# The third tap of the two value groups goes over ScalarE and GpSimd, and every engine's loop gets a new order

## The chip, the cores and the metric

The kernel runs on all 8 cores of one Trainium2 chip. Each core works on a quarter batch's half sequence of its own, and nothing is exchanged between cores. The metric is the device time of the slowest core in microseconds (us). Five engines of a core work side by side, each through its own list of instructions in a fixed order: TensorE (PE, with its weight loads shown as PEld), VectorE (DVE), ScalarE (ACT), GpSimd (POOL) and the queue that starts transfers (SP). They wait for each other by semaphores only.

## What is computed

One layer: layer norm, a gated delta-rule attention with 16 key heads and 32 value heads (two value heads to a key head), times the silu of a mixture of experts. What matters here is the short causal convolution ahead of the attention, and the chain that uses it:

```python
mixed = hidden_states @ W_qkv
xp = jnp.pad(mixed, ((0, 0), (KC - 1, 0), (0, 0)))          # KC = 4 taps
conv = sum((xp[:, i:i + T, :] * conv_w[:, i] for i in range(KC)))
mixed = _silu(conv)
q, k, v = jnp.split(mixed, [key_dim, 2 * key_dim], axis=-1)
...
S = S * jnp.exp(gt)[..., None, None]                         # per step of the scan
kS = jnp.einsum('bhk,bhkv->bhv', kt, S)
S = S + bt[..., None, None] * kt[..., :, None] * (vt - kS)[..., None, :]
o = jnp.einsum('bhk,bhkv->bhv', qt, S)
```

The kernel does the scan by chunks of 128 tokens: per head it builds 128x128 triangular systems, inverts them, and carries a 128x256 state through four chunks.

## The kernel before

**A head and a step.** Every engine has a loop `for s in STEPS`. In step s an engine prepares head s (projection, convolution, the triangular matrices and their inverse), runs the scan of head s-1 (four chunks, one after the other), and finishes head s-2 (gate, transpose, output projection). The rest of the calls in a loop body are the mixture's matmuls in the first and the last steps. The order of the calls in a loop body is the order on that engine; it was written out by hand, call by call, and nothing reorders it.

**The convolution.** `project` (L464) leaves a group of channels of head s in PSUM: group 0 is q (256 tokens only), 1 is k, 2 and 3 are the two v groups. The order of the groups is 1, 0, 2, 3. ScalarE's `first_tap` (L880) copies the group scaled by the last tap's weight into `conv` in SBUF. VectorE's `taps` (L1272) then adds the three other taps, each a multiply by a weight and an add, with the shifted PSUM group and `conv` as inputs. ScalarE's `silu` (L895) follows, and `by_token` (L483) transposes. Groups 1 and 2 share PSUM bank 1, and group 3 shares bank 5 with `halves_x` (L566) and `project_z` (L635), so `project_z` waits until all taps of head s are done.

**The path of a step.** At its start ScalarE has, one behind the other: `take_join`, `exp_decay` with a table load, `first_tap` of group 0, `take_halves`, `squares` of head s-2 (L997), `squares_by_token` (L908), `first_tap` of group 2, `place` (L964). VectorE: `halves`, `taps` of group 2 (L1272), `b_of_head` twice (L1301, `bmat`), `new_state` (L1404), `diagonal_blocks` (L1320: four copies of 32x256 from `bmat` to `bq`, both in SBUF), `residual` of chunk 1 (L1387). TensorE's `solve` of chunk 1 (L601) needs that residual; then come ScalarE's `upd` (L978), `add_to_state` (L610), `project_z` (L635), the state reads, `spread_rows` (L512), the next `solve`, `project_out`, and the merges of small 32x32 matmuls (L520, L528).

**GpSimd** in a step: `output_norms` (L1642 to L1648; it waits for ScalarE's `squares`), `decays_by_beta` (L1576, `decay_b`), `gating` (L1657, `z<-z,o_r`, and L1661, `gated<-z,o`: both inputs of both lie in SBUF), `k_norms` (L1616), masks (L1580), `decays_upto` (L1559), `rows8` (L1592), `decayed_k` (L1609), `mask_scores` (L1565), `q_norms`.

**The SP queue** loads the weights of a head (`load_in`, `load_z`, `load_out`) and, in steps 1 to 8, `load_scales`: broadcasts of the experts' weights over the partitions. VectorE's `routed_hidden` (L1254) uses them.

Of the kernel before, what the change touches and what calls it, by code (L numbers as in the profile page):

```python
# [90 lines left out]
def layer_block(nc, dram, out):  # L91
# [21 lines left out]
    with ExitStack() as ctx:  # L113
# [46 lines left out]
        mixed = sb("mixed", [P, 2, T])  # L160
        q_sq, k_sq = sb("q_sq", [P, NO]), sb("k_sq", [P, NC_])
# [92 lines left out]
        kept_k = sem("kept_k")  # L254
        log_ps, zr_done = sem("log_ps"), sem("zr_done")
# [4 lines left out]
        X8 = 2 * R - 2  # L260
        PREP = 4
# [29 lines left out]
        def _(sp):  # L291
# [14 lines left out]
            def load_in(h):  # L306

                sp.wait_ge(proj_ps, counts(h - 1)(4))
                sp.wait_ge(tap_done, counts(h - 1)(12))
                sp.dma_start(w_in[h % 2][:, :], dram["w_in"][h]).then_inc(win_in[h % 2], 16)  # L310
# [26 lines left out]
            for s in STEPS:  # L337
                if s == 2:
                    load_scales(2)
                if live(s + 1) and s > -1:  # L340
                    load_in(s + 1)
                if s == 3:
                    load_scales(4)
                if live(s - 1):
                    load_z(s - 1)
                if s == 2:
                    load_scales(3)
                if live(s - 1):
                    load_out(s - 1)
                if s == 1:  # L350
                    store_routing()
                    load_scales(0)
                if s == 8:
                    load_scales(5)
                if s == 1:
                    load_scales(1)
# [6 lines left out]
        def _(pe):  # L363
# [79 lines left out]
            def project(h, j):  # L443
# [8 lines left out]
                if j == 2:  # L452

                    pe.wait_ge(tap_done, c(12) + 3)
# [13 lines left out]
            def by_token(h, j):  # L468
# [3 lines left out]
                if j == 0:  # L472
                    pe.wait_ge(tap_done, c(12) + 9)
# [154 lines left out]
            def project_z(h, i):  # L628

                if i == 0:  # L630
                    pe.wait_ge(wz_in[h % 2], 16 * (h // 2 + 1))
                    pe.wait_ge(tap_done, counts(h + 2)(12))
# [34 lines left out]
            for s in STEPS:  # L667
                if live(s - 2):
                    attend(s - 2, 3)
                if s == NK + 1:  # L670
                    down(1, 0)
                if live(s - 1):
                    halves_w(s - 1)
                if s == NK + 1:
                    down(1, 1)
                if live(s) and s > 0:
                    by_token(s, 1)
                if s == NK + 1:
                    down(1, 2)
                if s == 0:  # L680
                    hidden(7)
                    project(0, 3)
                if live(s) and s > 0:
                    project(s, 2)
                if live(s - 1):
                    halves_x(s - 1)
                if live(s) and s > 0:
                    k_products(s, 1)
                if s == NK + 1:
                    down(1, 3)  # L690
                if s == NK:
                    down(0, 3)
                if live(s - 1):
                    solve(s - 1, 0)
                if s == NK + 1:
                    down(1, 4)
                if live(s - 1):
                    add_to_state(s - 1, 0)
                if s == 0:
                    routing_rows()  # L700
                    hidden(8)
                    hidden(9)
                if s == NK:
                    down(0, 4)
                if s == 0:
                    hidden(10)
                if live(s) and s > 0:
                    project(s, 3)
                if live(s):
                    by_token(s, 0)  # L710
                if live(s - 1):
                    read_state(s - 1, 1)
                if live(s):
                    k_products(s, 0)
                if s == 0:
                    hidden(11)
                if live(s - 2):
                    gated_transpose(s - 2)
                if s == 0:
                    hidden(12)  # L720
                    hidden(13)
                if live(s):
                    by_token(s, 2)
                if live(s - 1):
                    solve(s - 1, 1)
                if s == NK:
                    down(0, 5)
# [4 lines left out]
                if s == NK + 1:  # L732
                    down(1, 5)
                if live(s):
                    spread_rows(s)
                if s == 0:
                    hidden(14)
                if live(s - 1):
# [10 lines left out]
                if s == -1:  # L749
                    transpose_x()  # L750
                if live(s):
                    merge_w(s, 0)
                if s == -1:
                    hidden(0)
# [4 lines left out]
                if s == -1:  # L759
                    hidden(1)  # L760
                if live(s):
                    merge_x(s, 0)
                if live(s + 1):
# [3 lines left out]
                if s == -1:  # L767
                    project(0, 0)
                if live(s):
                    by_token(s, 3)  # L770
                    merge_w(s, 1)
                if live(s + 1) and s > -1:
                    log_decays(s + 1, 0)
                if s == -1:
                    hidden(2)
                    log_decays(0, 0)
                    decay_sums()
                    hidden(3)
                    log_decays(0, 1)
                    hidden(4)  # L780
                    project(0, 2)
# [4 lines left out]
                if s == -1:  # L786
                    k_products(0, 1)
                    by_token(0, 1)
                    hidden(5)
# [4 lines left out]
                if s == -1:  # L794
                    hidden(6)
                if live(s):
                    join_w(s)
                if live(s + 1) and s > -1:
                    project(s + 1, 0)
                if s == NK - 1:  # L800
                    down(0, 2)
                if live(s):
                    join_x(s)

        @block.scalar
        def _(act):
# [75 lines left out]

            def silu(h, j):
# [870 lines left out]
```

## Time and profile before

| | us |
|---|---|
| three runs | 617.77, 611.10, 616.98 (median 616.98) |
| the profiled execution | 614.62 |
| its spans, cores 0 to 7 | 612.8, 608.0, 609.1, 600.9, 607.8, 602.4, 607.5, 608.4 |
| busy in the span of core 0 | PE 550.2, PEld 399.9, DVE 403.5, ACT 357.0, POOL 240.8 |
| mean granted clock of cores 0 to 7 | 0.979, 0.985, 0.986, 0.994, 0.985, 0.989, 0.983, 0.983 |

The profile shows the slowest core, core 0. Its time is the profiled execution's 614.62 us less 1.8 us ahead of the first and behind the last instruction. Step 1 begins at 75 us and step 16 at 576.5 us, so some 500 us of the span are 15 steps of about 32 to 38 us each. [...]

### The profile page before, as it was taken

What the parts mean: (1) busy time and instruction counts of PE and PEld (TensorE: products, weight loads), DVE (VectorE), ACT (ScalarE), POOL (GpSimd) and SP (SyncE); (2) the same over time, 40 slices, a digit from 0 to 9 for tenths busy, and PEclk for the clock granted to TensorE, in tenths of its full rate; (3) what the DMA queues carried; (4) which work ended last, traced back from release to release, by engine and by line L of the source; (5) the groups of instructions that cost most, each with busy time, mean ns of one, the idle gap of its engine ahead of it and who ended that gap; (6) DMA issues with size and microseconds to landing.
All of it is one profiled execution on the core that took longest, in us unless ns stands there. A gap on an engine that the chain in (4) does not pass through costs nothing.

```text
span 612.8 us, 20338 instructions; the slowest of 8 cores (600.9 to 612.8 us)
## 1 busy us (share of the span) xinstructions
PE 550.2 (90%) x7947; PEld 399.9 (65%) x7947; DVE 403.5 (66%) x1090; ACT 357.0 (58%) x1012; POOL 240.8 (39%) x376
## 2 busy tenths in 40 slices
PE   3999788888898999899888999999989999999986
PEld 2777556655667666676656666666667666766765
DVE  3766366783858686866748586868777676868321
ACT  1554545836576666667475766667584848585321
POOL 2023042531718181725416181716253443534302
PEclk9999889998999999998989999999999999999999
DMA  8902304050201010010502010010202020100000
GB/s 222 332 26 71 79 2 97 2 96 3 68 5 55 20 51 23 7 65 2 83 8 70 4 52 21 29 45 2 71 2 72 2 87 4 36 3 19 3 1 17
DMA packets 12466, 28.51 MB, mean 47 GB/s; under 512 B 1602, under 2 KB 5204, under 8 KB 11988
## 3 DMA queue, kind: packets, MB, share of 16 engines
q1 hardware_dynamic: 12372, 27.22, 16.2%
q8 instruction: 64, 1.05, 0.7%
q14 instruction: 30, 0.25, 0.1%
HBM read 26.94 MB, written 0.27 MB: 44 GB/s over the span
## 4 chain that ended last, share of the span: by engine, by line
PE 62%; DVE 16%; ACT 10%; issue 9%; POOL 1%; DMA 1%; ACTq 0%; SPq 0%; DVEq 0%; POOLq 0%
PE rps L464 14%; PE rps L423 5%; PE rps L578 4%; DVE conv L1272 4%; PE rps L610 3%; PE rps L501 3%; DVE x L1343 3%; DVE t L1340 3%; PE rps L635 3%; PE rps L436 3%; PE rps L558 3%; PE rps L601 3%; PE rps L528 3%; PE rps L483 3%; ACT upd L978 2%
## 5 line engine op out<-in xcount | busy, mean ns | idle before, releaser
L1272 DVE SCALAR_TENSOR_TENSOR conv<-rps,w_in,conv 128x509 f32<-128x509 f32 (+2 forms) x192 | 130.6, 680 | 29.7 <-ACT conv L880 25.1
L464 PE MATMUL rps<-xnT,w_in 128*128 128x512 f32 (+1 forms) x256 | 113.9, 570 | 0.0
L1642 POOL TENSOR_TENSOR o_t<-o_sq,q_mean 128x4 f32<-128x4 f32 x16 | 4.0, 249 | 179.5 <-ACT o_squares L997 179.5
L880 ACT ACTIVATE conv<-rps,w_in 128x512 f32<-128x512 f32 x64 | 40.8, 638 | 52.3 <-PE rps L464 51.9
L464 PEld LDWEIGHTS rps<-xnT,w_in 128*128 128x128 f32 x256 | 45.4, 196 | 27.0 <-issue 24.6
L610 PE MATMUL rps<-upd,kw 128*128 128x128 f32 x192 | 31.6, 287 | 21.8 <-ACT upd L978 21.8
L986 ACT ACTIVATE from_state<-rps,prep 128x128 f32<-128x128 f32 x64 | 20.1, 364 | 52.7 <-PE rps L582 51.7
L1565 POOL TENSOR_SCALAR_AFFINE_SELECT scores<-scores 128x512 f32<-128x512 f32 x16 | 10.2, 637 | 99.1 <-DVE scores L1310 99.1
L1576 POOL TENSOR_TENSOR decay_b<-decay,beta_k 128x512 f32<-128x512 f32 x32 | 32.6, 1042 | 31.7 <-DVE beta_k L1287 31.0
L1387 DVE SCALAR_TENSOR_TENSOR resid<-rps,prep,v 128x128 f32<-128x128 f32 x96 | 29.3, 346 | 23.9 <-PE rps L578 23.4
L610 PEld LDWEIGHTS rps<-upd,kw 128*128 128x128 f32 x192 | 26.3, 190 | 28.0 <-issue 27.2
L978 ACT ACTIVATE upd<-rps 128x256 f32<-128x256 f32 x64 | 24.6, 385 | 29.9 <-PE rps L601 29.9
L1374 DVE COPY invT<-rps 32x256 f32<-32x256 f32 x16 | 6.7, 417 | 52.1 <-PE rps L548 52.1
L528 PEld LDWEIGHTS rps<-xq,wq 32*32 32x32 f32 x2048 | 21.4, 106 | 24.0 <-issue 13.3
L928 ACT ACTIVATE v<-rps,k_norm 128x128 f32<-128x128 f32 x128 | 36.9, 390 | 0.0
L401 PE MATMUL rps<-g_upto,cst 128*128 128x512 f32 x64 | 36.3, 650 | 0.0
L635 PE MATMUL rps<-w_z,xnT 128*128 128x256 f32 x128 | 34.0, 388 | 2.4 <-issue 0.7
L601 PE MATMUL rps<-resid,inv 128*128 128x128 f32 x192 | 33.3, 297 | 1.4 <-DVE resid L1387 1.4
L520 PEld LDWEIGHTS rps<-xqT,bqs 32*32 32x32 f32 x2048 | 21.1, 106 | 18.0 <-issue 18.0
L520 PE MATMUL rps<-xqT,bqs 32*32 32x32 f32 x2048 | 24.3, 194 | 9.2 <-issue 4.5
L578 PE MATMUL rps<-state,qkT 128*128 128x256 f32 x96 | 31.9, 414 | 0.0
L601 PEld LDWEIGHTS rps<-resid,inv 128*128 128x128 f32 x192 | 25.5, 193 | 8.0 <-DVE resid L1387 7.3
(178 smaller groups left out, 1367.1 us busy)
## 6 DMA issues: line engine op xcount, KB each, us to landing
w_in<-in_w_in SPq DMA_DIRECT2D x16, 520.0 KB, 3.6
w_z<-in_w_z SPq DMA_DIRECT2D x16, 256.0 KB, 3.7
w_out<-in_w_out SPq DMA_DIRECT2D x16, 256.0 KB, 2.8
wd<-in_ffn_down SPq DMA_DIRECT2D x1, 2176.0 KB, 21.6
wg<-comb_rows SPq DMA_DIRECT2D x10, 128.0 KB, 7.2
wg<-in_ffn_gate SPq DMA_DIRECT2D x1, 1024.0 KB, 13.0
wu<-in_ffn_up SPq DMA_DIRECT2D x1, 1024.0 KB, 15.7
wg<-in_ffn_gate SPq DMA_DIRECT2D x1, 640.0 KB, 9.0
```

The costliest lines, as they stand in the source:

```text
L401: nc.tensor.matmul(ps[LOG_BANK[g]][:, :], cst[:, AFTER:AFTER + P], g_upto[:, g * NC_:(g + 1) * NC_, :].rearrange("p u t -> p (u t)"), star ...
L464: done = nc.tensor.matmul(ps[PROJ_BANK[j]][:, 0:T - t0], w_in[h % 2][:, k * 4 * P + j * P:k * 4 * P + (j + 1) * P], xnT[:, k, t0:T], start ...
L520: done = nc.tensor.matmul(ps[TRI][rows, u * Q:(u + 1) * Q], bqs[lv % 2][rows, u, :], xqT[h % 2][rows, u, :], start=True, stop=True)
L528: done = nc.tensor.matmul(ps[TRI][rows, (U + u) * Q:(U + u + 1) * Q], wq[rows, u, :], xq[h % 2][rows, u, :], start=True, stop=True)
L578: nc.tensor.matmul(ps[SCAN][:, 0:REP * P], qkT[h % 2][:, 1, cs], state[:, :], start=True, stop=True).then_inc(ks_ps, 1)
L601: done = nc.tensor.matmul(ps[SCAN][:, g * P:(g + 1) * P], inv[h % 2][:, g * NC_ + i, :], rhs, start=True, stop=True)
L610: done = nc.tensor.matmul(ps[SCAN][:, (REP + g) * P:(REP + g + 1) * P], kw[h % 2][:, g * NC_ + i, :], upd[:, g * P:(g + 1) * P], start=Tru ...
L635: done = nc.tensor.matmul(ps[Z_BANK][:, i * D:(i + 1) * D], xnT[:, k, T0 + i * C:T0 + (i + 1) * C], w_z[h % 2][:, k, :], start=(k == 0), s ...
L880: nc.scalar.activation(conv[:, j, span(j)], src, ACT.Copy, scale=w_in[h % 2][:, TAPS + j * KC + KC - 1:TAPS + (j + 1) * KC]).then_inc(conv ...
L928: done = nc.scalar.activation(v[h % 2][:, j * NC_ + i, :], ps[TOK_BANK[2 + j]][:, i * C:(i + 1) * C], ACT.Copy, scale=k_norm[:, i:i + 1])
L978: nc.scalar.activation(upd[:, :], ps[SCAN][:, 0:REP * P], ACT.Copy).then_inc(upd_done, 1)
L1272: nc.vector.scalar_tensor_tensor(dst, src, w_in[h % 2][:, k:k + 1], dst, ALU.mult, ALU.add).then_inc(tap_done, 1)
```

## The change

For the v groups (2 and 3) VectorE adds two taps instead of three. ScalarE's new `side_tap` copies the same PSUM group, scaled by the third tap's weight, into a new SBUF buffer `side`, and GpSimd's new `add_side` adds `side`, one token shifted, to `conv`. `silu` of a v group waits for that add, and whoever waited for the taps to free a PSUM bank now waits for `side_tap` too.

```diff
+        side = sb("side", [P, 2, T])
+        TAPPED = (0, 3, 6, 8, 10)
...
+            def side_tap(h, j):
+
+                c, k = counts(h), TAPS + j * KC + KC - 2
+                act.wait_ge(side_done, c(2) - 3 + j)
+                act.wait_ge(proj_ps, c(4) + j + 1)
+                nc.scalar.activation(side[:, j - 2, 0:T - 1], ps[PROJ_BANK[j]][:, 0:T - 1], ACT.Copy, scale=w_in[h % 2][:, k:k + 1]).then_inc(side_kept, 1)
+
...
-                act.wait_ge(tap_done, c(12) + 3 * ORDER.index(j) + 3)
+                if j < 2:
+                    act.wait_ge(tap_done, c(TAPPED[-1]) + TAPPED[ORDER.index(j) + 1])
+                else:
+                    act.wait_ge(side_done, c(2) + j - 1)
...
-                for t in range(KC - 1):
+                for t in range(TAPPED[i + 1] - TAPPED[i]):
...
                         dve.wait_ge(conv0_done, c(4) + i + 1)
+                        if j >= 2:
+                            dve.wait_ge(side_kept, c(2) + j - 1)
...
+            def add_side(h, j):
+
+                c = counts(h)
+                pool.wait_ge(side_kept, c(2) + j - 1)
+                pool.wait_ge(tap_done, c(TAPPED[-1]) + TAPPED[j + 1])
+                nc.gpsimd.tensor_tensor(conv[:, j, 1:T], conv[:, j, 1:T], side[:, j - 2, 0:T - 1], ALU.add).then_inc(side_done, 1)
```

All five loop bodies are written in a new order. On SP the last three parts of `load_scales` stand one step earlier or directly behind the others. The order at three places follows.

GpSimd, from `output_norms` of head s-1 to the first mask of head s. Before:

```order
L1642 TENSOR_TENSOR o_t<-o_sq,q_mean 128x4
L1644 TENSOR_TENSOR o_t<-o_t,eps 128x4
L1646 TENSOR_TENSOR o_n<-o_t,mhalf 128x4
L1648 TENSOR_TENSOR o_r<-o_n,q_scale 128x4
L1576 TENSOR_TENSOR decay_b<-decay,beta_k 128x512 x2
L1657 TENSOR_TENSOR z<-z,o_r 128x512
L1661 TENSOR_TENSOR gated<-z,o 128x512
L1616 TENSOR_TENSOR k_norm<-k_t,half 128x4
L1580 TENSOR_TENSOR bqs<-bq,cst 128x256
L1559 AFFINE_SELECT g_upto<-g_all 128x1024
```

GpSimd at the same place of the changed kernel:

```order
L1662 TENSOR_TENSOR o_t<-o_sq,q_mean 128x4
L1664 TENSOR_TENSOR o_t<-o_t,eps 128x4
L1666 TENSOR_TENSOR o_n<-o_t,mhalf 128x4
L1668 TENSOR_TENSOR o_r<-o_n,q_scale 128x4
L1578 AFFINE_SELECT scores<-scores 128x512
L1589 TENSOR_TENSOR decay_b<-decay,beta_k 128x512 x2
L1572 AFFINE_SELECT g_upto<-g_all 128x1024
L1677 TENSOR_TENSOR z<-z,o_r 128x512
L1681 TENSOR_TENSOR gated<-z,o 128x512
L1593 TENSOR_TENSOR bq<-bq,cst 128x256
L1630 TENSOR_TENSOR conv<-conv,side 128x511
```

`mask_scores` and `decays_upto` have moved ahead of `gating`; the masks, `k_norms` and the new add (L1630) stand behind it.

ScalarE at the start of a step, from `take_halves` to the first `upd`. Before:

```order
L969 ACTIVATE wh<-rps 64x512
L997 ACTIVATE o_squares,o_sq<-o 128x128 x2
L908 ACTIVATE conv,k_sq<-rps 128x128 x4
L880 ACTIVATE conv<-rps,w_in 128x512
L964 ACTIVATE inv<-xq 32x8x32 x2
L978 ACTIVATE upd<-rps 128x256
```

ScalarE there in the changed kernel:

```order
L979 ACTIVATE wh<-rps 64x512
L1007 ACTIVATE o_squares,o_sq<-o 128x128 x2
L918 ACTIVATE conv,k_sq<-rps 128x128 x4
L974 ACTIVATE inv<-xq 32x8x32 x2
L888 ACTIVATE side<-rps,w_in 128x511
L880 ACTIVATE conv<-rps,w_in 128x512
L988 ACTIVATE upd<-rps 128x256
```

`first_tap` of group 2 now has `place` (L974) and the new `side_tap` (L888) ahead of it.

TensorE from `solve` of chunk 0 to `project_out`. Before:

```order
L601 MATMUL rps<-v,inv 128x128 x2
L610 MATMUL rps<-upd,kw 128x128 x2
L464 MATMUL rps<-xnT,w_in 128x512 x2
L483 MATMUL rps<-cst,qkT 128x128 x2
L578 MATMUL rps<-state,qkT 128x256
L501 MATMUL rps<-qkT 128x128 x2
L648 MATMUL rps<-cst,gated 128x128 x4
L483 MATMUL rps<-cst,mixed 128x128 x4
L601 MATMUL rps<-resid,inv 128x128 x2
L610 MATMUL rps<-upd,kw 128x128 x2
L635 MATMUL rps<-w_z,xnT 128x256 x2
```

TensorE there in the changed kernel:

```order
L603 MATMUL rps<-v,inv 128x128 x2
L465 MATMUL rps<-xnT,w_in 128x512 x2
L612 MATMUL rps<-upd,kw 128x128 x2
L503 MATMUL rps<-qkT 128x128 x2
L580 MATMUL rps<-state,qkT 128x256
L603 MATMUL rps<-resid,inv 128x128 x2
L651 MATMUL rps<-cst,gated 128x128 x4
L485 MATMUL rps<-cst,qkT 128x128 x2
L612 MATMUL rps<-upd,kw 128x128 x2
L638 MATMUL rps<-w_z,xnT 128x256 x2
```

`project` of group 3 now stands between the first solve and its `add_to_state`; the transposes of `gated` and of group 0 stand between the second solve and its `add_to_state`; and `by_token` of group 2 (L485 on `mixed`) has gone behind `spread_rows`. From the merges (L522) to the end of a step the order is as before.

## Rows read from the trace of the kernel before

**Rows 1.** Chain of work that ended last, share of the span by engine

```profile
PE 62%; DVE 16%; ACT 10%; issue 9%; POOL 1%; DMA 1%; ACTq 0%; SPq 0%; DVEq 0%; POOLq 0%
```

**Rows 2.** Windows by step: from:to, us, busy per engine (instructions), granted clock, DMA

```profile
245.50:278.25 32.75, 30.14 (x477) 21.29 (x475) 24.37 (x63) 21.24 (x61) 15.44 (x23) 1.00 0.11 35
...
447.17:479.41 32.24, 30.35 (x482) 21.78 (x483) 23.34 (x63) 21.27 (x62) 14.74 (x23) 1.00 0.11 35
```

**Rows 3.** Timeline of PE, a clean step: start, us, line, [idle before <-releaser]

```profile
457.94 0.61 PE L483 MATMUL rps<-cst,mixed 128*128 128x128 f32 x4
458.38 0.61 PE L601 MATMUL rps<-resid,inv 128*128 128x128 f32 x4
459.69 0.68 PE L610 MATMUL rps<-upd,kw 128*128 128x128 f32 x4 [0.69 <-ACT upd L978]
460.51 1.10 PE L635 MATMUL rps<-w_z,xnT 128*128 128x256 f32 x4
...
467.37 0.74 PE L520 MATMUL rps<-xqT,bqs 32*32 32x32 f32 x64
```

**Rows 4.** Timeline of ACT, start of the same step

```profile
451.02 0.70 ACT L880 ACTIVATE conv<-rps,w_in 128x512 f32<-128x512 f32 x1
451.59 0.84 ACT L964 ACTIVATE inv<-xq 32x256 f32<-32x256 f32 x2
```

**Rows 5.** Timeline of DVE, the same step

```profile
452.58 2.30 DVE L1272 SCALAR_TENSOR_TENSOR conv<-rps,w_in,conv 128x509 f32<-128x509 f32 x3
454.80 1.28 DVE L1301 TENSOR_TENSOR bmat<-rps,decay_b 128x512 f32<-128x512 f32 x2
...
456.32 1.22 DVE L1320 COPY bq<-bmat 32x256 f32<-32x256 f32 x4
457.58 0.61 DVE L1387 SCALAR_TENSOR_TENSOR resid<-rps,prep,v 128x128 f32<-128x128 f32 x2
```

**Rows 6.** Timeline of POOL, the same step

```profile
450.14 0.20 POOL L1642 TENSOR_TENSOR o_t<-o_sq,q_mean 128x4 f32<-128x4 f32 x1 [10.24 <-ACT o_squares L997]
...
452.03 2.04 POOL L1576 TENSOR_TENSOR decay_b<-decay,beta_k 128x512 f32<-128x512 f32 x2
454.03 1.04 POOL L1657 TENSOR_TENSOR z<-z,o_r 128x512 f32<-128x512 f32 x1
...
456.38 1.21 POOL L1616 TENSOR_TENSOR k_norm<-k_t,half 128x4 f32<-128x4 f32 x1
...
458.38 1.09 POOL L1559 TENSOR_SCALAR_AFFINE_SELECT g_upto<-g_all 128x1024 f32<-128x1024 f32 x1
...
469.86 0.64 POOL L1565 TENSOR_SCALAR_AFFINE_SELECT scores<-scores 128x512 f32<-128x512 f32 x1 [6.19 <-DVE scores L1310]
```

**Rows 7.** Timelines of DVE and POOL in the step of 245.50, and startup's k_norm

```profile
254.14 1.88 DVE L1320 COPY bq<-bmat 32x256 f32<-32x256 f32 x4
...
253.65 1.27 POOL L1661 TENSOR_TENSOR gated<-z,o 128x512 f32<-128x512 f32 x1
...
39.48 1.01 POOL L1616 TENSOR_TENSOR k_norm<-k_t,half 128x4 f32<-128x4 f32 x1
```

**Rows 8.** VectorE's diagonal copies and routed products, ns min/median/max; POOL beside the longest

```profile
L1320 DVE COPY bq<-bmat x64: 271/284/927, 43.3 to 554.1; 32x256 f32<-32x256 f32 x64
...
L1254 DVE TENSOR_TENSOR wu<-wu,wg x6: 681/932/1602, 133.9 to 337.3; 128x768 f32<-128x768 f32 x5, 128x512 f32<-128x512 f32 x1
...
295.33 0.83 POOL L1609 TENSOR_TENSOR kw<-kw,wsuf_b 128x384 f32<-128x384 f32 x1 [0.17 <-POOL kw L1609]
```

**Rows 9.** PE timeline and a window around an idle time; the broadcasts' DMA issues

```profile
310.20 0.74 PE L528 MATMUL rps<-xq,wq 32*32 32x32 f32 x36 [2.24 <-issue]
...
310.00:314.00 4.00, 3.80 (x60) 2.25 (x61) 0.87 (x2) 1.72 (x5) 0.00 (x0) 0.57 0.01 4
...
wg<-comb_rows SPq DMA_DIRECT2D x10, 128.0 KB, 7.2
```

**Rows 10.** Timeline of PE at the end, ahead of the last head's first solve

```profile
579.41 2.51 PE L436 MATMUL rps<-wd,wu 128*128 128x256 f32 x6
```

More of the change, by code:

```diff
@@ L337, in _ @@
             for s in STEPS:
[L338 to L349, printed above, removed]
+                if live(s) and s > 0:
+                    load_in(s)
                 if s == 1:
@@ L667, in _ @@
             for s in STEPS:
[L668 to L673, printed above, removed]
+                if s == 0:
+                    hidden(5)
+                    k_products(0, 1)
                 if s == NK + 1:
                     down(1, 1)
+                    down(1, 2)
+                if s == 0:
+                    hidden(6)
+                    hidden(7)
                 if live(s) and s > 0:
                     by_token(s, 1)
[L678 to L683, printed above, removed]
                     project(s, 2)
@@ L686, in _ @@
                     halves_x(s - 1)
+                if s == NK + 1:
+                    down(1, 3)
                 if live(s) and s > 0:
                     k_products(s, 1)
[L689 to L692, printed above, removed]
+                if s == 0:
+                    hidden(8)
                 if live(s - 1):
                     solve(s - 1, 0)
+                if live(s) and s > 0:
+                    project(s, 3)
                 if s == NK + 1:
@@ L705, in _ @@
                 if s == 0:
-                    hidden(10)
-                if live(s) and s > 0:
-                    project(s, 3)
+                    hidden(11)
+                    routing_rows()
+                    hidden(12)
+                    hidden(13)
+                if live(s - 1):
+                    solve(s - 1, 1)
+                if live(s - 2):
+                    gated_transpose(s - 2)
                 if live(s):
                     by_token(s, 0)
[L711 to L727, printed above, removed]
                 if live(s - 1):
@@ L1043, in _ @@
                 if s == 0:
-                    hidden_gate(7)
+                    squares_by_token(0, 1)
+                if live(s) and s > 0:
+                    side_tap(s, 2)
+                    first_tap(s, 2)
                 if live(s - 1):
                     take_updates(s - 1, 0)
-                if s == 0:
-                    hidden_gate(8)
-                    hidden_gate(9)
-                    silu(0, 0)
                 if live(s) and s > 0:
@@ L1054, in _ @@
                     first_tap(s, 3)
-                if live(s) and s > 0:
-                    silu(s, 2)
+                if s == 0:
+                    hidden_gate(6)
+                if live(s):
+                    side_tap(s, 3)
+                if s == 0:
+                    hidden_gate(7)
+                if live(s - 1):
+                    take_updates(s - 1, 1)
+                if s == 0:
+                    hidden_gate(8)
+                if live(s - 2):
+                    take_transposes(s - 2)
+                if s == 0:
+                    hidden_gate(9)
+                if s == NK + 1:
+                    mixture_gate()
                 if s == 0:
```

307 lines of the change are left out of this document (160 added, 147 removed).

## Prediction

> **What bounds the kernel now.** I read the chain of waits first: TensorE holds 62% of the chain that ended last, VectorE 16%, ScalarE 10% and GpSimd 1% [rows 1]. So I look for idle time of TensorE, and ask of every other engine only what makes TensorE wait. The windows by step come next: the clean step from 447.17 takes 32.24 us at clock 1.00, with TensorE busy for 30.35 [rows 2]. At most 1.9 us of a clean step can be had by covering waits. TensorE's timeline shows where they are: 0.69 ahead of `add_to_state` of chunk 1, about as much ahead of the first `add_to_state`, and a wait ahead of `project_z`, which starts 0.82 after the add [rows 3]. VectorE is busy 23.3 of the 32.2 us, ScalarE 21.3, GpSimd 14.7 [rows 2]: none of them is full. They matter by order alone.
>
> The narrow place is the start of a step. There VectorE runs taps of group 2, `bmat`, `new_state`, four diagonal copies and the residual of chunk 1, one behind the other, with no gap worth the name from 452.58 to 458.19 [rows 5], and TensorE's second solve starts at 458.38 [rows 3], as soon as that residual is there. Before the change TensorE fills the time until then with transposes, so this chain just fits.
>
> **Fewer taps.** Three taps take 2.30 us [rows 5], 0.77 each. VectorE loses two of them in a step, 1.53 us. ScalarE gains two scaled copies of about 0.7, by `first_tap` of the same shape [rows 4]; it has 11 us of idle time in a step. GpSimd gains two adds with two full inputs in SBUF. `gated` is the nearest row, 1.27 [rows 7], so 2.5 us of 17.5 idle ones. All three lie off TensorE's path by their busy time. `silu` of a v group comes after the add, but its transposes now stand far later. I cost these at nothing; without that cover each late add would cost up to its 1.27.
>
> **ScalarE's order.** `first_tap` of group 2 started at 451.02 and `place` took 0.84 behind it [rows 4]. Now `place` and `side_tap` go first, so `first_tap` ends about 453.1, and the two taps (1.53) about 454.6 instead of 454.8. On the path the tap that was taken away buys 0.2 us, not 0.77. `bmat` then ends at about 455.9. The first `add_to_state` now stands behind `project` of group 3 and ends near 455.7 to 455.9, so `new_state` can't go earlier either, and the diagonal copies become ready at 456.1, against 456.32 before [rows 5].
>
> **GpSimd's order.** This is the term that decides. The engine starts at 450.14 on ScalarE's `squares`, reaches `decay_b` at 452.03 (2.04 us), `z` at 454.03 (1.04), then `gated` (1.27) [rows 6, 7]. Before the change `gated` was over by 456.4, just as the diagonal copies began at 456.32. Now `mask_scores` (0.64) and `decays_upto` (1.09) [rows 6] stand ahead of `gating`: `decay_b` ends at 452.03 + 0.64 + 2.04 = 454.7, `g_upto` at 455.8, `z` runs from 455.8 to 456.8, and `gated` from 456.9 to 458.1. The diagonal copies want to run from 456.1 to 457.3. So `gating` falls on top of them.
>
> What that costs is seen in one step of before. At 254.14 the same four copies took 1.88 instead of 1.22, while `gated` ran from 253.65 to 254.92 [rows 7], and the longest copy took 927 ns against a median of 284 [rows 8]: it stood until `gated` was over. That step took 32.75 instead of 32.24 [rows 2]. The routed product shows the same thing from the other side, 1602 ns beside GpSimd's `kw` against a median of 932 [rows 8].
>
> Whether the lock also changes hands between two copies is the next question. `k_norm` was issued at 456.38, among the copies, and took 1.21 [rows 6] against 1.01 with nothing beside it [rows 7]. So it got in after one copy and not after all four (1.22). By this I let copy 1 wait for `z` until 456.8, `gated` enter behind it, and copies 2 to 4 wait until 458.2. They end at about 459.0, the residual starts there instead of at 457.58, and the second solve at 459.8 instead of 458.38 [rows 3, 5]: +1.42. [...]
>
> **From that solve to the first merge.** `project_z` no longer waits for the taps: it followed the add by 0.82, and a start right behind it takes 0.45, which gives back 0.37 [rows 3]. The transposes of group 2, 0.44 from their start to the next row's [rows 3], now stand behind that solve: +0.44. The wait of 0.15 ahead of the first merge goes. The merge at 467.37 [rows 3] is thus 1.42 - 0.37 + 0.44 - 0.15 = 1.34 us late. Behind the merges TensorE's order is as before, so that the step is 1.34 longer: 33.6. The collision needs `gating` of head s-2 and a prepared head, so it can occur in steps 2 to 15, which makes 14 x 1.34 = +18.8.
>
> **Clock.** With the transposes gone from ahead of it, TensorE has nothing from about 457.0 to 459.8, so it idles 2.8 us. [...] Where waits on other engines follow, a slow clock costs less. The bounds are 0 and 1.6 a step; I take 1.0 in ten of the fourteen steps: +10.
>
> **Start, end, fetches.** At the end `down(0, 3)`, 2.51 [rows 10], leaves the way of the last head's first solve: -1.5, with bounds 0 and -2.5. Startup is in a new order, with no row for it: nothing, with bounds of 2.24 either way, the longest stall of the rows. The `load_scales` broadcasts (10 issues, median 7.2 us to land [rows 9]) stand elsewhere on SP by up to one step. A stall moved is worth at most those 2.24 twice, either way; I take nothing.
>
> **Sum.** 614.6 (profiled execution; the median of the three runs is 617.0, 0.4% above) + 18.8 + 10 - 1.5 = 641.9. I predict 642.
>
> **Rivals.**
> (a) The collision without the clock: TensorE's idle time is filled in part or the clock stays. 614.6 + 18.8 - 1.5 = 632. The row at 310 speaks against it, a single price and a shorter idle time; for it speaks that no step here has had such idle time so regularly.
> (b) The copies keep the lock once they have it. They wait for `z` until 456.8, run 1.22 and end at 458.0; the second solve is 0.45 late and the step 0.45 - 0.37 + 0.44 - 0.15 = 0.37 longer: 614.6 + 5.2 - 1.5 = 618, no change. The `k_norm` row speaks against it, though its excess is only 0.20.
> (c) No collision, so faster. GpSimd's chain hangs on when ScalarE's `squares` end at the start of a step. If it runs 2 us earlier, `gated` is over when the copies start at 456.1; if it runs 1.6 us later, `z` (455.8) starts only when they are done. Then the second solve comes 0.23 earlier than before and each step gains 0.23 + 0.37 - 0.44 + 0.15 = 0.31: 15 steps, 4.7 us, and 614.6 - 4.7 - 1.5 = 608. The waits ahead of the adds and of `project_z`, which go in any case, speak for it. The `o_t` row [rows 6], which the `squares` release, speaks against it: what ScalarE has ahead of them is as before. A partial shift ends between (c) and (a).
> (d) Something of the start, the broadcasts or the new adds of GpSimd beside `substitute` costs 0.5 a step, as in the step of 32.75 [rows 2], on top of (b): some 625.
>
> **How the numbers follow.** Chances: forecast 0.40, (a) 0.20, (b) 0.14, (c) 0.18, (d) 0.08. A measurement of this kernel can tell about 1%, 6 us, from no change. Slower by more than that (over 623) holds the forecast, (a) and most of (d): 0.66. Within it lie (b) and a little of (c) and (d): 0.14. Faster holds (c) and what of (b) falls lower: 0.20. The forecast's own range is 632 (no fall) to 657 (1.6 in all 14 steps, and startup's 2.24). For 8 in 10 the range must take in (b) and the upper part of (c): 609 to 657.
>
> **What would show it.** Right: copies of L1336 (the diagonal copies' new line) whose longest takes over 1 us in every step from 2 on, `z` and `gated` beside them, an idle time of TensorE of 2 to 3 us ahead of the second solve released by the residual, steps of 33.6 us or, with the clock down, nearer 34.5. The waits of `project_z` and of the first two adds are gone. Wrong: copies that stay at 0.28, then (c); copies late by one instruction and then back to back, then (b); idle time with clock 1.00 behind it, then (a). The forecast stands or falls with the place of `gated` against the copies, which I put together from durations of one step to about 0.3 us.

## The result and the profile after

| | us |
|---|---|
| before, median of 4 runs (the three listed ahead and 614.42) | 615.7 (611.1 to 617.8) |
| changed kernel, median of 4 runs | 650.05 (646.2 to 661.2) |
| ratio, 95% interval | 1.055 (1.046 to 1.064) |
| forecast | 642 (609 to 657) |

The change makes the kernel 5.5% slower. The time lies in the range, 8 us above the forecast. In some executions the cores of one die, or of both, ran at a lower clock (the kernel before in one of 667.33 us at 0.83 to 0.84 on cores 0 to 3 and 0.98 to 1.00 on the others, e10_best in one of 662.85 us at 0.82 to 0.83 on all eight); the ratios, here and below, leave these out (here the one of 661.2, with 0.92 on cores 2 and 3), the medians and ranges do not.

The profile of the changed kernel is that of its slowest core, core 7 (span 648.3 us in an execution of 649.97). The chain that ended last, by engine, answers to [rows 1]:

```profile
PE 40%; DVE 26%; ACT 16%; issue 12%; POOL 4%; DMA 1%; DVEq 0%; ACTq 0%; POOLq 0%; SPq 0%
```

TensorE has lost 22 points of the chain, VectorE has gained 10. What TensorE waited for (total us, times, longest), in the changed kernel:

```profile
PE rps L603 <- DVE resid L1403: 34.7, 17, 2.9
PE rps L522 <- DVE xqT L1370: 12.6, 14, 1.1
...
PE rps L612 <- ACT upd L988: 1.9, 4, 0.6
```

and in the kernel before:

```profile
PE rps L610 <- ACT upd L978: 21.8, 32, 1.1
...
PE rps L520 <- DVE xqT L1354: 3.0, 4, 1.3
...
PE rps L601 <- DVE resid L1387: 1.4, 4, 0.4
```

The waits ahead of the adds have gone, as the new order meant them to: 21.8 us became 1.9. In their place stands the residual ahead of the second solve, 1.4 us before and 34.7 now. The first merge (L522) waits for `xqT` as well, 12.6 instead of 3.0.

A step of the changed kernel, first VectorE (start, us):

```profile
480.11 1.28 DVE L1317 TENSOR_TENSOR bmat<-rps,decay_b 128x512 f32<-128x512 f32 x2
481.30 0.41 DVE L1420 COPY state<-rps 128x256 f32<-128x256 f32 x1
481.63 2.60 DVE L1336 COPY bq<-bmat 32x256 f32<-32x256 f32 x4
484.27 0.61 DVE L1403 SCALAR_TENSOR_TENSOR resid<-rps,prep,v 128x128 f32<-128x128 f32 x2
```

then GpSimd beside it:

```profile
477.42 0.64 POOL L1578 TENSOR_SCALAR_AFFINE_SELECT scores<-scores 128x512 f32<-128x512 f32 x1
478.02 2.04 POOL L1589 TENSOR_TENSOR decay_b<-decay,beta_k 128x512 f32<-128x512 f32 x2
480.01 1.09 POOL L1572 TENSOR_SCALAR_AFFINE_SELECT g_upto<-g_all 128x1024 f32<-128x1024 f32 x1
481.07 1.04 POOL L1677 TENSOR_TENSOR z<-z,o_r 128x512 f32<-128x512 f32 x1
482.19 1.26 POOL L1681 TENSOR_TENSOR gated<-z,o 128x512 f32<-128x512 f32 x1
```

and TensorE:

```profile
481.86 0.67 PE L580 MATMUL rps<-state,qkT 128*128 128x256 f32 x2
484.93 0.71 PE L603 MATMUL rps<-resid,inv 128*128 128x128 f32 x4 [2.40 <-DVE resid L1403]
...
486.29 0.68 PE L612 MATMUL rps<-upd,kw 128*128 128x128 f32 x4
486.81 1.03 PE L638 MATMUL rps<-w_z,xnT 128*128 128x256 f32 x4
...
494.17 0.74 PE L522 MATMUL rps<-xqT,bqs 32*32 32x32 f32 x64 [0.34 <-DVE xqT L1370]
```

The copies come due while `z` runs, and `gated` follows among them. They take 2.60 us where they took 1.22 [rows 5], and the residual starts 2.97 behind `new_state`'s start instead of 1.59 (455.99 to 457.58). TensorE idles for 2.40. One by one they take 0.62 (behind `z`), 1.31 (behind `gated`), 0.28 and 0.29. Over the whole run the longest copy is 1315 ns, the median 290.

The windows from one step's copies to the next (from:to, us, busy of PE, PEld, DVE, ACT, POOL, granted clock, DMA), answering to [rows 2]:

```profile
481.63:515.20 33.57, 30.48 (x484) 21.77 (x484) 24.04 (x62) 22.41 (x64) 17.17 (x26) 1.00 0.11 34
446.20:481.63 35.43, 31.77 (x484) 23.34 (x484) 24.52 (x61) 22.42 (x64) 16.91 (x26) 0.95 0.10 32
409.51:446.20 36.69, 32.94 (x484) 24.35 (x484) 24.68 (x61) 22.41 (x64) 16.89 (x26) 0.91 0.10 31
```

Where the clock stays, a step takes 33.57. That is rare: of the 13 steps between 121.34 and 587.40, 11 show a clock of 0.95 or 0.91 and take 35 us or more. Two things are thus added to a step: 1.3 us behind the late copies, and, in the two slower steps shown, 1.9 and 3.1 us where the clock falls behind the idle time.

### The profile page after: what moved, and what is told of

It is laid out like the page before. It is cut to its first block, busy times and chain, and to the rows that moved or that the text cites. A ratio compares the mean times of both kernels' runs of the same rounds, so it can differ in the third digit from the quotient of the medians.

```text
span 648.3 us, 20485 instructions; the slowest of 8 cores (638.3 to 648.3 us)
## 1 busy us (share of the span) xinstructions
PE 566.0 (87%) x7947; PEld 419.3 (65%) x7947; DVE 414.5 (64%) x1058; ACT 375.9 (58%) x1045; POOL 276.2 (43%) x408
## 4 chain that ended last, share of the span: by engine, by line
PE 40%; DVE 26%; ACT 16%; issue 12%; POOL 4%; DMA 1%; DVEq 0%; ACTq 0%; POOLq 0%; SPq 0%
PE rps L465 7%; DVE conv L1288 5%; DVE x L1359 5%; POOL decay_b L1589 4%; DVE bq L1336 4%; PE rps L424 4%; PE rps L638 3%; PE rps L603 3%; PE rps L580 3%; PE rps L612 3%; DVE t L1356 3%; PE rps L437 3%; DVE resid L1403 2%; PE rps L522 2%; ACT conv L918 2%
## 5 line engine op out<-in xcount | busy, mean ns | idle before, releaser
L1288 DVE SCALAR_TENSOR_TENSOR conv<-rps,w_in,conv 128x509 f32<-128x509 f32 (+3 forms) x160 | 106.8, 668 | 38.9 <-ACT conv L880 35.3
L465 PE MATMUL rps<-xnT,w_in 128*128 128x512 f32 (+1 forms) x256 | 110.8, 556 | 1.9 <-DVE conv L1288 1.0
L603 PE MATMUL rps<-resid,inv 128*128 128x128 f32 x192 | 37.5, 325 | 34.7 <-DVE resid L1403 34.7
L603 PEld LDWEIGHTS rps<-resid,inv 128*128 128x128 f32 x192 | 29.0, 217 | 42.2 <-DVE resid L1403 41.5
L1630 POOL TENSOR_TENSOR conv<-conv,side 128x511 f32<-128x511 f32 x32 | 40.6, 1269 | 0.0
L612 PEld LDWEIGHTS rps<-upd,kw 128*128 128x128 f32 x192 | 32.9, 226 | 11.3 <-issue 10.5
L638 PE MATMUL rps<-w_z,xnT 128*128 128x256 f32 x128 | 39.4, 438 | 0.0
L522 PE MATMUL rps<-xqT,bqs 32*32 32x32 f32 x2048 | 24.4, 195 | 16.8 <-DVE xqT L1370 12.6
L1336 DVE COPY bq<-bmat 32x256 f32<-32x256 f32 x64 | 36.7, 574 | 1.5
L522 PEld LDWEIGHTS rps<-xqT,bqs 32*32 32x32 f32 x2048 | 21.2, 106 | 25.6 <-issue 24.2
L1015 ACT ACTIVATE z<-rps 128x512 f32<-128x512 f32 x16 | 9.6, 597 | 48.4 <-PE rps L638 48.4
L612 PE MATMUL rps<-upd,kw 128*128 128x128 f32 x192 | 35.2, 314 | 1.9 <-ACT upd L988 1.9
```

The costliest lines, as they stand in the source:

```text
L465: done = nc.tensor.matmul(ps[PROJ_BANK[j]][:, 0:T - t0], w_in[h % 2][:, k * 4 * P + j * P:k * 4 * P + (j + 1) * P], xnT[:, k, t0:T], start ...
L522: done = nc.tensor.matmul(ps[TRI][rows, u * Q:(u + 1) * Q], bqs[lv % 2][rows, u, :], xqT[h % 2][rows, u, :], start=True, stop=True)
L603: done = nc.tensor.matmul(ps[SCAN][:, g * P:(g + 1) * P], inv[h % 2][:, g * NC_ + i, :], rhs, start=True, stop=True)
L612: done = nc.tensor.matmul(ps[SCAN][:, (REP + g) * P:(REP + g + 1) * P], kw[h % 2][:, g * NC_ + i, :], upd[:, g * P:(g + 1) * P], start=Tru ...
L638: done = nc.tensor.matmul(ps[Z_BANK][:, i * D:(i + 1) * D], xnT[:, k, T0 + i * C:T0 + (i + 1) * C], w_z[h % 2][:, k, :], start=(k == 0), s ...
L1288: nc.vector.scalar_tensor_tensor(dst, src, w_in[h % 2][:, k:k + 1], dst, ALU.mult, ALU.add).then_inc(tap_done, 1)
```

## The experiments

In this table a clean step is one from copies to copies with nothing else in it; times are in us, the last column is the median, and the ratios below are to runs of the kernel before made beside each experiment. The clock column counts, of the 13 steps from the third set of copies on, those below 1.00. In the changed kernel, e1_hoist, e2_hoist_mask and e3_hoist_upto each counted step falls within 5 us of its copies' start, that is, behind the second solve. In the other kernels the falls come 14 to 25 us behind the copies, at other idle times (in e12_hoist_sp two of the three).

| kernel | idle ahead of the second solve | steps below 1.00 | clean step | us |
|---|---|---|---|---|
| before | 0 | 3 | 32.24 | 615.7 |
| changed | 2.40 | 11 | 33.57 | 650.05 |
| e1_hoist | 1.16 | 1 | 32.12 | 614.94 |
| e3_hoist_upto | 1.68 | 5 | 32.63 | 635.64 |
| e2_hoist_mask | 1.98 | 8 | 33.1 | 638.96 |
| e8_fill2 | 0.68 | 1 | 33.36 | 631.48 |
| e4_fill | 0 | 1 | 34.43 | 642.13 |
| e7_before_late | 0.27 | 1 | 33.44 | 631.52 |
| e9_three_hoist | 1.02 | 1 | 32.84 | 628.32 |
| e10_best | 0.51 | 1 | 31.74 | 617.43 |
| e11_best_sp | 0.51 | 2 | 31.74 | 614.36 |
| e12_hoist_sp | 1.16 | 3 | 32.12 | 619.45 |

**Gating early again (e1_hoist).** Only GpSimd's loop of the changed kernel is edited:

```diff
                 if live(s + 1):
                     decays_by_beta(s + 1, 0)
                     decays_by_beta(s + 1, 1)
-                if live(s + 2):
-                    decays_upto(s + 2)
                 if live(s - 1):
                     gating(s - 1)
...
+                if live(s + 1):
+                    mask_scores(s + 1)
+                if live(s + 2):
+                    decays_upto(s + 2)
                 if live(s):
                     output_norms(s)
-                if live(s + 1):
-                    mask_scores(s + 1)
```

> The changed kernel with only GpSimd's order altered: decays_upto and mask_scores go ahead of output_norms, into the time in which GpSimd waits for ScalarE's squares, so that gating follows decays_by_beta at once. Theory (collision of gating with the diagonal copies, and the clock that falls behind it): gated ends 1.7 us earlier, about 0.2 us behind the start of the copies; the four copies take 1.2 to 1.5 us instead of 2.60, the wait ahead of the second solve shrinks from 2.4 to about 1.2 us, the clock stays at 1.00 and a clean step takes about 32.1 us: 605 to 620 us in all. Rival (the cost lies in the new order of the other engines, or in the side tap's adds): the copies get shorter but the time stays over 635 us.

Measured: 614.94 us, ratio to before 1.001 (0.997 to 1.005). All 34 us are gone with the place of two GpSimd operations. GpSimd and VectorE in a step of it:

```profile
482.51 1.04 POOL L1677 TENSOR_TENSOR z<-z,o_r 128x512 f32<-128x512 f32 x1
483.62 1.27 POOL L1681 TENSOR_TENSOR gated<-z,o 128x512 f32<-128x512 f32 x1
```

```profile
484.63 1.36 DVE L1336 COPY bq<-bmat 32x256 f32<-32x256 f32 x4
486.03 0.61 DVE L1403 SCALAR_TENSOR_TENSOR resid<-rps,prep,v 128x128 f32<-128x128 f32 x2
```

`gated` ends 0.26 behind the copies' start and they take 1.36. The step is 32.12 us at clock 1.00, the 32.1 that was expected:

```profile
484.63:516.75 32.12, 30.49 (x484) 21.77 (x484) 22.48 (x61) 22.44 (x64) 17.15 (x26) 1.00 0.15 43
```

So neither the side taps nor the new order of the other four engines causes the loss: together they come to nothing once `gating` is early.

**Half of it (e2_hoist_mask, e3_hoist_upto).** The same edit with only `mask_scores` (0.64) or only `decays_upto` (1.09) moved.

> The changed kernel with only mask_scores (0.64 us) ahead of output_norms; decays_upto stays between decays_by_beta and gating. Theory: gated now starts at about the same time as the copies and gets in first, so that they wait until its end and then run back to back; its end is 0.6 us earlier, but copy 1 no longer slips in ahead of it, so that the residual gains only 0.1 to 0.3 us of the 1.25 that are lost: 640 to 650 us, nearly as slow as the changed kernel. Rival (cost in proportion to how late gating is): a third of the loss comes back, 636 to 640 us.

> The changed kernel with only decays_upto (1.09 us) ahead of output_norms; mask_scores stays behind it. Theory: gated ends about 1.1 us earlier than in the changed kernel, 0.7 us behind the copies' start, has the port when they come, and they take 0.75 + 1.2 = 1.95 us; the second solve's wait is about 1.75 us; steps of 32.7 us where the clock stays, 622 to 632 us. Between the first experiment (614.9) and the one with mask_scores alone (639.0).

Measured: 638.96 (ratio 1.038, 1.027 to 1.048) and 635.64 (1.032, 1.021 to 1.042). Both came out otherwise than the theories had them: 638.96 lies in the range of the first run's rival, where the cost goes by how late `gating` is, and 635.64 above the second's 622 to 632. In the first, VectorE's copies and GpSimd's `gated` came due within 0.04 us of each other:

```profile
474.53 2.19 DVE L1336 COPY bq<-bmat 32x256 f32<-32x256 f32 x4
476.75 0.61 DVE L1403 SCALAR_TENSOR_TENSOR resid<-rps,prep,v 128x128 f32<-128x128 f32 x2
```

```profile
474.57 1.36 POOL L1681 TENSOR_TENSOR gated<-z,o 128x512 f32<-128x512 f32 x1
```

The copies came first, one of them got through (`gated` took 1.36 instead of 1.27), and the other three waited. The four took 2.19, 0.41 less than in the changed kernel, where I had expected 0.1 to 0.3. By these rows it counted which of the two came due first, one instruction at a time: 0.04 us of lead let one copy through (0.27), then came `gated`, and the copy behind it took 1.25.

In the second the copies did as expected (1.88, expected 1.95) and the clean step too (32.63, expected 32.7), but the time did not: I had taken about 1.75 us of idle time to leave the clock alone in most steps, an estimate of mine. Two steps of that run (windows as above):

```profile
504.15:536.78 32.63, 30.49 (x484) 21.77 (x484) 22.99 (x61) 22.41 (x64) 17.10 (x26) 1.00 0.14 42
...
436.04:471.53 35.49, 31.68 (x484) 23.33 (x484) 24.68 (x62) 22.42 (x64) 16.97 (x26) 0.95 0.10 32
```

Both had 1.68 us idle ahead of the second solve. Five of the 13 steps went the second way and took at least 2.9 us longer. An idle time of this length made the fall possible here, not certain.

**TensorE kept at work (e4_fill, e8_fill2).** The changed kernel, with extra matmuls in the idle time, four calls and then two:

```diff
+            def filler(h, n):
+                pe.wait_ge(x32_done, counts(h)(3))
+                for _ in range(n):
+                    nc.tensor.matmul(ps[GT_BANK][:, :], ident, xnT[:, 0, :], start=True, stop=True)
...
+                if live(s) and live(s - 2):
+                    filler(s, 4)          # e8_fill2: 2
                 if live(s - 1):
                     solve(s - 1, 1)
```

> The changed kernel with four more matmuls of 128x512 (about 1.9 us, results never read, in a bank that is written afresh by the transposes of gated) on TensorE ahead of the second solve, in the time in which it waits for the residual. GpSimd and VectorE are untouched, so the copies still take 2.60 us. Theory (a good part of the loss is the clock): the clock stays at 1.00 behind the solve, every step takes 33.6 us as the best ones do, 630 to 638 us in all. Rival (the loss is the wait alone): no gain, 648 to 655 us.

> The changed kernel with half as much extra work ahead of the second solve as in the run before this one of that kind: each 128x512 call is two matmuls of about 0.45 us there, so four calls were 3.6 us and pushed the solve about 0.9 us past its residual (34.4 us a step at clock 1.00). Two calls are 1.8 us, inside the 2.4 us of idle time. Theory (the loss is the collision plus the clock): copies 2.60, clock 1.00, every step 33.6 us, 626 to 634 us in all, so that the difference to the changed kernel's 650 is the price of the clock. Rival (the earlier gain had another cause, the clock costs less): 640 us or more.

Measured: 642.13 (ratio 1.042, 1.034 to 1.050) and 631.48 (1.025, 1.018 to 1.032). The four calls were 3.6 us and not the 1.9 that I had worked out, since each is two matmuls of about 0.45:

```profile
473.06 3.60 PE L590 MATMUL rps<-xnT,cst 128*128 128x512 f32 x8
476.50 0.61 PE L609 MATMUL rps<-resid,inv 128*128 128x128 f32 x4
```

They pushed the solve 0.9 us past its residual, so that a clean step took 34.43 and the time lies between the two expected ranges. Two calls fit. A step of that run, the copies still at 2.60:

```profile
364.22:397.57 33.35, 32.20 (x488) 22.52 (x488) 23.71 (x61) 22.43 (x64) 17.10 (x26) 1.00 0.11 34
```

TensorE does more and the kernel is 18.6 us faster than the changed one (650.05 - 631.48). Most of this is the price of the clock. A clean step is also 0.21 shorter (33.36 against 33.57), as the product `xq` ahead of the first merge takes 0.76 there and not 0.97 (492.58 in the changed kernel), which in 13 steps makes 2.7 us; about 16 are left for the clock. The rest, 631.5 against 615.7, is the collision's, net of what the other changes give and take.

**GpSimd's order in the kernel before (e7_before_late).** The mirror of the first experiment: in the kernel before, `mask_scores` goes behind `output_norms` and `decays_upto` between `decays_by_beta` and `gating`.

```diff
-                if live(s + 1):
-                    decays_upto(s + 1)
...
+                    q_norms(s)
+                if live(s - 1):
+                    output_norms(s - 1)
+                if live(s):
                     mask_scores(s)
-                    q_norms(s)
-                if live(s - 1):
-                    output_norms(s - 1)
                 if live(s + 1):
                     decays_by_beta(s + 1, 0)
                     decays_by_beta(s + 1, 1)
+                if live(s + 2):
+                    decays_upto(s + 2)
                 if live(s - 1):
                     gating(s - 1)
```

> The kernel before with only GpSimd's order altered as in the change: mask_scores and decays_upto between output_norms and gating; three taps on VectorE, every other engine as before. Theory: the copies collide with gating as in the changed kernel and take 2.4 to 2.7 us, the second solve comes 1.4 us later, but TensorE has the transposes ahead of it and idles less than 1.5 us, so that the clock stays: about 33.6 us a clean step, 628 to 640 us. Rival (the collision only matters with the new order of the others): within 1% of before, 611 to 622 us.

Measured: 631.52, ratio 1.027 (1.019 to 1.035). The copies take 2.44, and TensorE in a step of it:

```profile
472.56 0.63 PE L648 MATMUL rps<-cst,gated 128*128 128x128 f32 x4 [0.45 <-POOL gated L1661]
473.03 0.60 PE L483 MATMUL rps<-cst,mixed 128*128 128x128 f32 x4
473.90 0.71 PE L601 MATMUL rps<-resid,inv 128*128 128x128 f32 x4 [0.27 <-DVE resid L1387]
```

The delay comes in two pieces, with transposes between them, and the clock stays at 1.00:

```profile
437.32:470.76 33.44, 30.80 (x483) 21.86 (x482) 24.55 (x63) 21.36 (x61) 14.49 (x24) 1.00 0.11 34
```

So GpSimd's order alone, in a kernel without side taps, brings the 2.7% that the collision costs, and by these rows the old order of TensorE keeps it from the other half.

**What the side taps are worth (e9_three_hoist).** The first experiment's kernel with three taps on VectorE again: `side_tap`, `add_side` and the waits on them removed, `TAPPED = (0, 3, 6, 9, 12)`.

> The first experiment's kernel (gating early) without the side taps: three taps on VectorE for both v groups again, no side_tap, no add_side; every loop in the new order. It tells what the side taps are worth in that order. By the rows of the first experiment: without side_tap the first tap of group 2 ends 0.7 us earlier on ScalarE and VectorE's third tap adds 0.77, so that the residual moves by about 0.1 us; the taps of group 3 end about 0.8 later and project_z waits for them: 0.5 to 0.9 us a step, 32.7 to 33.0, 620 to 628 us. Rival (the side taps are worth nothing, project_z has slack): within 1% of the first experiment, 609 to 619 us.

Measured: 628.32, ratio 1.019 (1.011 to 1.027), 13.4 us more than with the side taps (some 11 by the two ratios). TensorE and VectorE of a step:

```profile
465.54 1.10 PE L635 MATMUL rps<-w_z,xnT 128*128 128x256 f32 x4 [0.23 <-issue]
```

```profile
463.13 2.31 DVE L1276 SCALAR_TENSOR_TENSOR conv<-rps,w_in,conv 128x509 f32<-128x509 f32 x3
465.35 0.60 DVE L1329 TENSOR_REDUCE b<-bq 128x64 f32<-128x256 f32 x1
```

`project_z` waits for the third tap again, and everything that VectorE has behind it is 0.8 later. The clean step is 32.84 against 32.12. The side taps thus do help in the new order, by 0.7 us a step, about as much as that order costs without them.

**A version that was to beat both (e10_best, e11_best_sp, e12_hoist_sp).** On top of the first experiment, VectorE takes `new_state` ahead of `bmat` and the residual ahead of the copies; TensorE splits `project` of group 3 around the first add and takes `k_products` of group 0 behind the state's reading. (The lines that take the calls away from their old places on VectorE are left out below.)

```diff
-                    project(s, 3)
+                    project(s, 3, range(1))
...
                     add_to_state(s - 1, 0)
-                if live(s):
-                    k_products(s, 0)
+                if live(s) and s > 0:
+                    project(s, 3, range(1, KT))
...
                     read_state(s - 1, 1)
+                if live(s):
+                    k_products(s, 0)
...
+                if live(s - 1):
+                    new_state(s - 1, 0)
                 if live(s):
                     b_of_head(s, 0)
...
                 if live(s - 1):
                     residual(s - 1, 1)
+                if live(s):
+                    diagonal_blocks(s)
```

> The first experiment's kernel, with the order around the second solve altered: on VectorE new_state ahead of bmat, and the residual of chunk 1 ahead of the diagonal copies; on TensorE project of group 3 in two halves with the first add_to_state between them, and k_products of group 0 behind the state's reading. Theory: the residual no longer stands behind the copies (1.36 us), the second solve's wait falls from 1.2 to below 0.7 us, a clean step takes 31.3 to 31.8 us, 600 to 609 us in all, faster than before. Rival (the wait goes on to project_z, behind the taps of group 3, which the copies now hold up, and to the merges): 612 to 620 us.

> The kernel with the altered order around the second solve, with the SP queue's loop of the kernel before (the experts' scales load_scales at their old places). In the run without this the clean step was 31.74 us, but TensorE stood idle twice for 3.5 us, released by nothing that the profile shows, between 65 and 84 us, and reached the second head's copies 10 to 12 us later than the first experiment did. Theory (the scales' early broadcasts cause that): these two idle times are gone or no longer than the 2.2 us of before, the steps stay at 31.7, 598 to 608 us, faster than before. Rival (it is the new order of TensorE at startup): the idle times stay and so does the time, 610 to 620 us.

> The first experiment's kernel (gating early) with the SP queue's loop of the kernel before. It is the change without its new SP order and without the collision. Theory: the broadcasts' place moves single idle times of up to 5 us about, with little in the sum: 608 to 618 us, against 614.9. Rival (the new SP order costs or saves several us on its own): outside 607 to 622.

Measured: e10_best 617.43, ratio 0.999 (0.993 to 1.004); e11_best_sp 614.36, 0.995 (0.991 to 0.999); e12_hoist_sp 619.45, 1.003 (0.999 to 1.007). The clean step did what was expected, 31.74:

```profile
458.39:490.13 31.74, 30.33 (x482) 21.67 (x482) 22.19 (x62) 22.64 (x64) 17.21 (x25) 1.00 0.12 36
```

Part of what the second solve gained (0.51 of idle time ahead of it instead of 1.16) went to `project_z`, as the rival had it: the taps of group 3 now stand behind the copies, and `project_z` waits for them, 0.71 us a step:

```profile
459.65 1.53 DVE L1291 SCALAR_TENSOR_TENSOR conv<-rps,w_in,conv 128x509 f32<-128x509 f32 x2
461.29 1.10 PE L639 MATMUL rps<-w_z,xnT 128*128 128x256 f32 x4 [0.71 <-issue]
```

0.5 us less than before in some 13 steps should have given 6 to 7 us. It was given back at startup: in the profiled execution the third set of copies starts at 132.15, against 119.14 in the kernel before, and ahead of it the slowest core stood idle twice for 3.5 us:

```profile
73.52 0.45 PE L531 MATMUL rps<-xq,wq 32*32 32x32 f32 x31 [3.52 <-issue]
...
83.77 0.91 PE L561 MATMUL rps<-invT,bmat 64*64 64x64 f32 x7 [3.51 <-issue]
```

With the old SP order there were again idle times of that kind, at other places, 3.40 us at 72.25 and 5.32 us at 144.00. The kernel before has them too, 2.21 at 69.02 and 4.48 at 139.81:

```profile
139.81 0.79 PE L520 MATMUL rps<-xqT,bqs 32*32 32x32 f32 x42 [4.48 <-issue]
...
144.00 0.85 PE L526 MATMUL rps<-xqT,bqs 32*32 32x32 f32 x44 [5.32 <-issue]
```

e11_best_sp is the fastest kernel by its ratio, half a per cent, which falls short of the 598 to 608 us that I expected. The first experiment with the old SP order is not faster than without. Against the loads of the heads' weights, all six parts of `load_scales` stand one step earlier in the changed kernel's SP order. The longest of these idle times between 100 and 150 us, always ahead of a merge, goes with that order: with the old one it ends at 139.81 (before), 146.12 (e7_before_late), 144.00 (e11_best_sp) and 136.29 (e12_hoist_sp), with the new one at 103.33 (changed), 104.65 (e1_hoist), 106.82 (e9_three_hoist) and 114.00 (e10_best), and it is 3.9 to 6.1 us long in all of them. What makes these idle times is not settled: moving `load_scales` moves this one and doesn't remove it, and no run here took the broadcasts away.

## Why the prediction was right, and where it was off

- **The collision** went as described. `gated` ran from 482.19 to 483.45 while the copies wanted to run from 481.63; one copy went in between `z` and `gated` and the others waited. The four took 2.60 us; I had worked out 2.9 (456.1 to 459.0). Of what the prediction calls the lock, and the expectation of e3_hoist_upto the port, the rows show this alone: a copy due while `z` or `gated` ran took 0.62 and 1.31, the two with neither beside them 0.28 and 0.29, and `gated` went in between two copies. TensorE idled 2.40, not 2.8: the read of the state ended where I had put it, 4.25 behind the first solve's start (4.2 forecast), but the second solve came 6.65 behind it and not 7.0.
- **The first merge** came 15.89 us behind the first solve (478.28 to 494.17) against 14.57 before (452.80 to 467.37): +1.32, where the prediction had 1.34. That is partly luck in the pieces: the second solve was only 1.07 later relative to the first (6.65 against 5.58), and the wait ahead of the merge, which I let go away, grew to 0.34. The clean step of 33.57 and rival (a)'s 632, measured as 631.5 with the clock held, bear out the price of the collision. That the 632 is met to 0.5 us is partly luck too, as startup and the end came out otherwise (below).
- **The clock is the step that was off.** That a fall would follow the idle time was right (11 of 13 steps with 2.40 us of it in a clean one, 1 of 13 with 0.68 in e8_fill2), but the term was mis-sized: +10 in the sum, about 16 by the run with two extra calls. I put ten falls at 1.0 us, with 1.6 as the upper bound, from the one idle time of 2.24 at 310.20 [rows 9]. Both are estimates of mine: TensorE's 3.80 us of work in the window behind it, at a mean clock of 0.57, make 3.80 x 0.43 = 1.6, and no run shows 1.0 as the price of a fall. There were instead 11 falls in 13 steps, six with a mean clock of 0.95 and five with 0.91, and by the windows shown such steps are 1.9 and 3.1 us longer than a step without (35.43 and 36.69 against 33.57). The row at 310 showed one fall, which was over by 313.71 (from there to 316.00 the mean clock was 1.00), so it held nothing of the longer kind (6.9 us, below). My discount for waits on other engines was wrong as well: what TensorE does behind this solve is a packed row of matmuls, and the one wait in it grew. In the step of 446.20 the matmuls from the solve to the merge took 1.26 us longer than in the step of 481.63, and the wait ahead of the merge went from 0.34 to 0.94:

```profile
449.50 1.18 PE L603 MATMUL rps<-resid,inv 128*128 128x128 f32 x4 [2.39 <-DVE resid L1403]
...
460.60 0.74 PE L522 MATMUL rps<-xqT,bqs 32*32 32x32 f32 x64 [0.94 <-DVE xqT L1370]
```

- **Startup and the end** were off by less. In the two profiled executions the third set of copies starts at 121.34 instead of 119.14: startup cost 2.2, which the sum put at nothing. From the last set of copies to the end it is 60.9 against 59.6, 1.3 longer with a collision in it, so the 1.5 us for `down(0, 3)` do not show; its row of 2.51 stands at a mean clock of 0.59, and the same number of matmuls of that shape takes 1.56 at 573.57, at 1.00. The 13 steps between take 466.1 us against 434.1; of these 32.0 us, 17.3 are 13 times the clean step's 1.33, and 14.7 are left for the clock, net of the three falls and the idle times that the kernel before has in these steps. Of the 8 us above the forecast some 5 are thus the clock's, 2 startup's and 1 to 2 the end's.
- **A smaller term missed.** I took "something with the new adds of GpSimd beside `substitute`" for rival (d) alone. The merges' wait for `xqT` of 12.6 us is that kind of thing, though by other GpSimd operations. In the step of 446.20 three of `substitute`'s subtractions, both inputs in SBUF, ran while GpSimd did `bqs` (456.86) and `kw` (457.57, 458.56):

```profile
457.26 0.39 DVE L1359 TENSOR_TENSOR x<-x,t 128x24 f32<-128x24 f32 x1
457.68 0.17 DVE L1356 TENSOR_TENSOR t<-rps,x 128x16 f32<-128x16 f32 x1
457.89 0.53 DVE L1359 TENSOR_TENSOR x<-x,t 128x16 f32<-128x16 f32 x1
458.46 0.17 DVE L1356 TENSOR_TENSOR t<-rps,x 128x8 f32<-128x8 f32 x1
458.67 0.75 DVE L1359 TENSOR_TENSOR x<-x,t 128x8 f32<-128x8 f32 x1
```

  The products between them, with one input in PSUM, kept their 0.17. In the step of 481.63, where only GpSimd's operations of 128x4 and less ran beside them, the same three subtractions took 0.17 to 0.18; there it was `xq<-x,cst` that took 0.97 beside `bqs`, instead of 0.43 before the change.
- **No collision (c)** was not the case of this kernel, and its price was too good. With `gating` early the kernel came to 614.9, not 608: the clean step gained 0.12 us, not 0.31, as the copies still took 1.36 and the wait ahead of the merges stayed.

## What to carry to other kernels

Two operations of 1.7 us together, moved ahead in the order of an engine with 16 us of idle time a step, cost 34 us, because they moved a third operation onto another engine's copies. Before an operation is moved on GpSimd, look at what VectorE does at the same time with both operands in SBUF (here the copies, 2.60 us instead of 1.22), and at what waits behind that on VectorE. Then ask how long TensorE will idle in one piece: the same delay split in two by other work cost half as much here (631.5 against 650), and matmuls that nobody reads paid for themselves.

## What was not expected of the hardware

- VectorE's copies and GpSimd's `gated` took turns by single instructions, even with four copies in a row on VectorE: in e2_hoist_mask, with a lead of 0.04 us, one copy got through (0.27) and the other three ended only behind `gated` (1.36), the first of them after 1.25 us.
- The fall of the clock wasn't a matter of one length of idle time. With 1.16 us ahead of the second solve (e1_hoist) no step fell but one with 1.84; in the kernel with 1.68 us in a clean step 5 of 13 fell, in that with 1.98 us 8, in that with 2.40 us 11. A fall showed as a mean clock of 0.95 over a step or as 0.91, that is, 0.50 for a shorter or a longer part of it (3.40 us of the step of 446.20, from 449.60 to 453.00, and 6.88 us of the step of 409.51, from 411.98 to 418.86), and what decides between the two stayed open.
